# Three graph layers: where the sparse groups, the zeroing, the row stores and the chunk finishes stand between the dense products

## The edit

`groups_before` now spaces the 128 groups evenly from the 24th product to the 631st, one in about 4.78 products. The products with the identity that add a chunk's own rows stand in its last dense step in place of its first, and the first chunk waits for the rows tile by tile, in place of all of them. The rows are stored from ScalarE's queue in place of SyncE's. For the second and third layer GpSimd zeroes `acc`. VectorE multiplies and measures a chunk as soon as no window can touch it (chunks 0 to 10, between the last groups); two chunks are left for the end.

```diff
--- before.py
+++ after.py
@@ -21,8 +21,8 @@
 T1 = 320
 KB = 7
 NBUF = 4
-LEAD = 40
-PACE = 5
+LEAD = 24
+TAIL = 6
 QSTEP = 9
 KT = 8
 KR = 3
@@ -92,8 +92,10 @@
     DM = NCH * NT
     assert NT % KB == 0 and T1 % P in (0, 64) and T1 <= 3 * P and WA <= 512 * NCH and GT % GRP == 0 and NP_ % 512 == P
 
+    final_after = [-(-(-(-(512 * (c + 1) + E - N) // P) - T1) // GRP) - 1 for c in range(NCH)]
+
     def groups_before(d):
-        return max(0, min(GQ, int((d - LEAD) / PACE) + 1)) if d >= LEAD else 0
+        return min(GQ, (d - LEAD) * (GQ - 1) // (DM - TAIL - LEAD) + 1) if d >= LEAD else 0
 
     kv_tab = nc.dram_tensor("kv_tab", (N * R, 2 * D), F32, kind="Internal").ap()
     a_tab = nc.dram_tensor("a_tab", (NCH * NP_ * 512, 1), F32, kind="Internal").ap()
@@ -272,8 +274,8 @@
                              "deg_ready", "root_ready", "dinv_ready"))
         var_ready, std_ready, stat_done, shift_ready, y_set, xb_ready, den_turned, den_wide = (
             sem(n) for n in ("var_ready", "std_ready", "stat_done", "shift_ready", "y_set", "xb_ready", "den_turned", "den_wide"))
-        x1_turned, x1T_ready, rows_done, hrow_ready, acc_set, tab_complete = (
-            sem(n) for n in ("x1_turned", "x1T_ready", "rows_done", "hrow_ready", "acc_set", "tab_complete"))
+        x1_turned, x1T_ready, rows_done, hrow_ready, acc_set = (
+            sem(n) for n in ("x1_turned", "x1T_ready", "rows_done", "hrow_ready", "acc_set"))
         rows_saved = sem("rows_saved")
         src_ready = sem("src_ready")
         a_in = [sem(f"a_in{k}") for k in range(NBUF)]
@@ -432,24 +434,10 @@
                 n0 = b % (NT // KB) * KB
                 sp.dma_start(abuf[B % NBUF], a_chunks[c, :, n0:n0 + KB, :]).then_inc(a_in[B % NBUF], 16)
 
+            sp.wait_ge(cells_saved, 16 * T1)
+            sp.wait_ge(types_done, NT)
             for l in range(3):
-                if l:
-                    for b in range(NBUF):
-                        a_block(l, b)
-                for c, (c0, cw) in enumerate(CH):
-                    sp.wait_ge(hrow_ready, NCH * l + c + 1)
-                    rows, tiles = min(cw, N - c0), cw // P
-                    if rows == cw:
-                        sp.dma_start(h_tab[l][c0:c0 + rows, :].rearrange("(i p) f -> p i f", p=P),
-                                     xr[:, c0 // P:c0 // P + tiles, :]).then_inc(rows_saved, 16)
-                    else:
-                        assert tiles == 1
-                        sp.dma_start(h_tab[l][c0:N, :], xr[0:rows, c0 // P, :]).then_inc(rows_saved, 16)
-                sp.wait_ge(rows_saved, 16 * NCH * (l + 1))
-                sp.sem_inc(tab_complete, 1)
-                if l == 0:
-                    sp.wait_ge(cells_saved, 16 * T1)
-                for b in range(NBUF if l else 0, NBLK):
+                for b in range(NBLK):
                     a_block(l, b)
             for c, (c0, cw) in enumerate(CH):
                 sp.wait_ge(out_ready, c0 // P + cw // P)
@@ -531,7 +519,11 @@
                 scatter(t)
 
             for l in range(3):
-                pool.wait_ge(tab_complete, l + 1)
+                if l:
+                    for c, (c0, cw) in enumerate(CH):
+                        pool.wait_ge(rows_done, NCH * l + c + 1)
+                        G.memset(acc[:, c0:c0 + cw], 0.0).then_inc(acc_set, 1)
+                pool.wait_ge(rows_saved, 16 * NCH * (l + 1))
 
                 if l == 0:
                     pool.wait_ge(src_ready, 1)
@@ -728,6 +720,15 @@
                 act.wait_ge(x1_turned, c + 1)
                 S.activation(hd[:, c0:c0 + cw], bank[2 + c % 2][:, 0:cw], ACT.Copy).then_inc(x1T_ready, 1)
             for l in range(3):
+                for c, (c0, cw) in enumerate(CH):
+                    act.wait_ge(hrow_ready, NCH * l + c + 1)
+                    rows, tiles = min(cw, N - c0), cw // P
+                    if rows == cw:
+                        act.dma_start(h_tab[l][c0:c0 + rows, :].rearrange("(i p) f -> p i f", p=P),
+                                      xr[:, c0 // P:c0 // P + tiles, :]).then_inc(rows_saved, 16)
+                    else:
+                        assert tiles == 1
+                        act.dma_start(h_tab[l][c0:N, :], xr[0:rows, c0 // P, :]).then_inc(rows_saved, 16)
 
                 act.wait_ge(dense_added, NCH * l + 1)
                 if l:
@@ -980,6 +981,26 @@
             for l in range(3):
                 pe.wait_ge(win_added, GT * l)
                 fm, ready = (hd, x1T_ready) if l == 0 else (acc, act_ready)
+
+                def dense(k, n):
+
+                    c = DCH[k]
+                    o_, cw = bank[4 + (NCH * l + k) % 4], dcols(c)
+                    B = NBLK * l + (NT * k + n) // KB
+                    if n == 0 and NCH * l + k >= 4:
+                        pe.wait_ge(dense_added, NCH * l + k - 3)
+                    if n == 0 and k == 4:
+                        pe.wait_ge(aux_ready, l + 1)
+                    if n % KB == 0:
+                        pe.wait_ge(a_in[B % NBUF], 16 * (B // NBUF + 1))
+                    if n == NT - 1:
+                        for m in range(c * 4, min(NT, c * 4 + 4)):
+                            M.matmul(o_[:, (m - 4 * c) * P:(m - 4 * c + 1) * P], xr[:, m, :], ident[:, :],
+                                     start=False, stop=False)
+                    mm = M.matmul(o_[:, 0:cw], xr[:, n, :], abuf[B % NBUF][:, n % KB, 0:cw], start=n == 0, stop=n == NT - 1)
+                    if n % KB == KB - 1:
+                        mm.then_inc(a_used, 1)
+
                 for c, (c0, cw) in enumerate(CH):
                     pe.wait_ge(ready, NCH * max(0, l - 1) + c + 1)
                     if c >= 4:
@@ -988,26 +1009,12 @@
                         last = M.matmul(bank[c % 4][:, t * P:(t + 1) * P], fm[:, c0 + t * P:c0 + (t + 1) * P], wg[:, l, :],
                                         start=True, stop=True)
                     last.then_inc(rows_done, 1)
-                pe.wait_ge(hrow_ready, NCH * (l + 1))
                 q = 0
-                for k, c in enumerate(DCH):
-                    o_, cw = bank[4 + (NCH * l + k) % 4], dcols(c)
-                    if NCH * l + k >= 4:
-                        pe.wait_ge(dense_added, NCH * l + k - 3)
-                    if k == 4:
-                        pe.wait_ge(aux_ready, l + 1)
-                    own = range(c * 4, min(NT, c * 4 + 4))
+                for k in range(NCH):
                     for n in range(NT):
-                        B = NBLK * l + (NT * k + n) // KB
-                        if n % KB == 0:
-                            pe.wait_ge(a_in[B % NBUF], 16 * (B // NBUF + 1))
-                        mm = M.matmul(o_[:, 0:cw], xr[:, n, :], abuf[B % NBUF][:, n % KB, 0:cw], start=n == 0, stop=n == NT - 1)
-                        if n % KB == KB - 1:
-                            mm.then_inc(a_used, 1)
-                        if n == 0:
-                            for m in own:
-                                M.matmul(o_[:, (m - 4 * c) * P:(m - 4 * c + 1) * P], xr[:, m, :], ident[:, :],
-                                         start=False, stop=False)
+                        if k == 0 and n % 4 == 0:
+                            pe.wait_ge(hrow_ready, NCH * l + n // 4 + 1)
+                        dense(k, n)
                         while q < groups_before(NT * k + n + 1):
                             sums(l, q)
                             q += 1
@@ -1469,7 +1476,8 @@
                         dve.wait_ge(rows_saved, 16 * NCH * l)
                     V.tensor_tensor(xr[:, n0:n1, :], bank[c % 4][:, 0:cw].rearrange("p (t f) -> p t f", f=D),
                                     nodec[:, n0:n1, H:H + 1].to_broadcast([P, n1 - n0, D]), ALU.mult).then_inc(hrow_ready, 1)
-                    V.memset(acc[:, c0:c0 + cw], 0.0).then_inc(acc_set, 1)
+                    if l == 0:
+                        V.memset(acc[:, c0:c0 + cw], 0.0).then_inc(acc_set, 1)
                 dve.wait_ge(acc_set, NCH * (l + 1))
 
                 def weigh(q, s):
@@ -1510,10 +1518,17 @@
                     V.tensor_tensor(w_, w_, bank[q % NG][:, s * P:(s + 1) * P], ALU.add).then_inc(win_added, 1)
                     return W + 1
 
+                def finish(c):
+
+                    c0, cw = CH[c]
+                    dl.link(V.tensor_tensor(acc[:, c0:c0 + cw], acc[:, c0:c0 + cw], big[:, c0:c0 + cw], ALU.mult))
+                    dl.link(V.bn_stats(bst[:, c, :], acc[:, c0:min(c0 + cw, N)]))
+
                 for q in range(2):
                     for s in range(GRP):
                         weigh(q, s)
                 k = a = 0
+                left = [c for c in range(NCH) if c != DCH[-1]] + [DCH[-1]]
                 for q in range(GQ):
                     while k < NCH and groups_before(NT * (k + 1)) <= q:
                         add_dense(k, q * GRP)
@@ -1530,6 +1545,10 @@
                         for _ in range(2):
                             add_aux(a)
```

(10 more changed lines are left out.)

## The computation

```python
def gcn_conv(x, W, b, src, dst, ew, num_nodes):
    h = x @ W
    deg = segment_sum(ew, dst)
    dinv = where(deg > 0, rsqrt(deg), 0.0)
    norm = dinv[src] * ew * dinv[dst]
    return segment_sum(h[src] * norm[:, None], dst) + b

def batch_norm(x, gamma, beta):           # mean and variance over all nodes
    return (x - mu) * rsqrt(var + EPS) * gamma + beta

h = relu(batch_norm(gcn_conv(h, W1, b1, ...)))
h = relu(batch_norm(gcn_conv(h, W2, b2, ...)))
h = batch_norm(gcn_conv(h, W3, b3, ...))
```

## Baseline

| what | us |
|---|---|
| median of 3 runs | 4273.8 (4273.2 to 4280.07) |
| the profiled execution | 4267.15 |
| its span | 4264.7 |
| second layer: `h = x @ W` starts | 2761.15 |
| second layer: first dense product starts | 2777.44 |
| busy: TensorE, VectorE, GpSimd | 3509.2, 2409.9, 2613.6 |

### Profiler output for the unedited kernel

How to read it: one execution, slowest core, us unless ns; L and a number is a source line. 1 busy time by engine, 2 the same in 40 slices (tenths; PEclk the granted TensorE clock), 3 DMA queues, 4 the chain that set the end, 5 groups by cost and what they waited for, 6 DMA issues and landing times.

```text
span 4264.7 us, 57749 instructions
## 1 busy us (share of the span) xinstructions
PE 3509.2 (82%) x17006; PEld 2438.1 (57%) x17006; DVE 2409.9 (57%) x8286; ACT 1139.0 (27%) x2513; POOL 2613.6 (61%) x2737
## 2 busy tenths in 40 slices
PE   3788588888886666663899999699999969999993
PEld 3566577778786666642455555455555545555552
DVE  3555477877776565676255444545544454554446
ACT  1222478787776656514000000000000000000001
POOL 0000476666677777787577777467677746777772
PEclk9899788888887878786899999799999979999996
DMA  7999677787743333301787888488788848878871
GB/s 198 303 405 414 245 278 286 267 290 265 281 140 87 94 87 93 103 12 31 310 296 291 304 295 302 173 302 299 284 303 296 302 160 319 295 294 295 301 280 49
DMA packets 273376, 1026.64 MB, mean 241 GB/s; under 512 B 66086, under 2 KB 126021, under 8 KB 234160
## 3 DMA queue, kind: packets, MB, share of 16 engines
q1 hardware_dynamic: 157760, 714.07, 45.3%
q0 software_dynamic: 103792, 266.94, 19.2%
q10 hardware_dynamic: 11520, 41.95, 2.6%
HBM read 797.16 MB, written 225.58 MB: 240 GB/s over the span
## 4 chain that ended last, share of the span: by engine, by line
PE 59%; POOL 17%; DMA 7%; issue 7%; DVE 7%; SPq 2%; ACT 1%; POOLq 0%; DVEq 0%; ACTq 0%
PE bank L1004 38%; POOL arena L519 8%; PE bank L976 8%; POOL a_tab L499 7%; PE bank L844 4%; PE bank L859 3%; DMA arena<-in_edge_weight 3%; PE bank L862 3%; DMA kv_tab<-stage 2%; POOL stage L544 1%; PE bank L1009 1%; SPq L371 1%; DVE nodes L1542 1%; DVE sums L1541 1%; DMA blk_d<-oh 1%
## 5 line engine op out<-in xcount | busy, mean ns | idle before, releaser
L544 POOL DMA_INDIRECT stage<-h_tab,earr x1536 | 1453.1, 946 | 704.7 <-issue 361.8
L1004 PE MATMUL bank<-arena,xr 128*128 128x512 f32 (+1 forms) x3822 | 1692.7, 589 | 37.1 <-DMA arena<-a_tab 31.1
L1004 PEld LDWEIGHTS bank<-arena,xr 128*128 128x128 f32 x3822 | 697.5, 191 | 749.9 <-issue 743.6
L519 POOL DMA_INDIRECT arena<-kv_tab,idxr x832 | 801.1, 963 | 355.7 <-issue 241.5
L1510 DVE TENSOR_TENSOR sums<-sums,bank 128x128 f32 x1536 | 432.2, 281 | 806.0 <-PE bank L976 800.0
L1481 DVE TENSOR_SCALAR oh<-iota_j,earr 128x128 f32<-128x128 f32 x1536 | 585.8, 384 | 87.7 <-DVE sums L1501 44.4
L699 ACT ACTIVATE rs<-mv,epsc 128x49 f32<-128x49 f32 (+1 forms) x6 | 1.9, 316 | 2115.3 <-DVE mv L1544 2013.5
L976 PEld LDWEIGHTS bank<-oh,stage 128*128 128x128 f32 x3072 | 409.2, 196 | 234.3 <-issue 188.1
L844 PE MATMUL bank<-xr,arena 128*128 x3328 | 420.1, 284 | 75.4 <-DVE arena L1206 45.8
L976 PE MATMUL bank<-oh,stage 128*128 128x128 f32 x3072 | 421.1, 282 | 51.3 <-DMA stage<-h_tab,earr 41.9
L844 PEld LDWEIGHTS bank<-xr,arena 128*128 128x128 f32 x3328 | 400.1, 199 | 80.1 <-issue 78.9
(11 more groups left out here) (216 smaller groups left out, 2941.3 us busy)
## 6 DMA issues: line engine op xcount, KB each, us to landing
arena<-a_tab SPq DMA_DIRECT2D x273, 1792.0 KB
a_tab<-stage SPq DMA_DIRECT2D x60, 1792.0 KB
a_tab<-sums POOLq DMA_DIRECT2D x31, 1792.0 KB, 13.0
kv_tab<-stage SPq DMA_DIRECT2D x48, 768.0 KB, 10.4
arena<-rel_d SPq DMA_DIRECT2D x52, 512.0 KB, 15.4
stage<-h_tab,earr POOLq DMA_INDIRECT x1536
arena<-key_d ACTq DMA_DIRECT2D x40, 512.0 KB, 10.7
arena<-in_edge_weight ACTq DMA_DIRECT2D x40, 512.0 KB, 16.2
```

What stands on the lines that cost most here:

```text
L519: G.indirect_dma_start(kv[b % 3][:, t, :], None, kv_tab, bass.IndirectOffsetOnAxis(idxr[:, b % 3, t:t + 1], 0))\
L544: G.indirect_dma_start(gring[:, (q % NG) * GRP + s, :], None, h_tab[l], bass.IndirectOffsetOnAxis(src_i[:, t:t + 1], 0)).then_inc(row_land ...
L1004: mm = M.matmul(o_[:, 0:cw], xr[:, n, :], abuf[B % NBUF][:, n % KB, 0:cw], start=n == 0, stop=n == NT - 1)
```

## A guess before measuring

TensorE was taken to set the pace inside layers, GpSimd's gathers their ends. Savings of 44 us at each of two joints and 36 us at the end gave 4150 us; less a few microseconds' gain, 4156 us, between 4135 and 4190 us.

## Measured

Change in run time: -2.3%.

| | before | after |
|---|---|---|
| median, us | 4276.93 (4 runs, 4273.2 to 4330.56) | 4173.28 (4 runs, 4169.88 to 4179.52) |
| profiled execution, us | 4267.15 | 4169.88 |
| its span, us | 4264.7 | 4168.0 |
| busy: TensorE, VectorE, GpSimd, us | 3509.2, 2409.9, 2613.6 | 3509.2, 2377.9, 2628.0 |

The ratio after to before on record is 0.9774, with a 95% interval of 0.976 to 0.9787. It is not the quotient of the two medians above (0.9758): these four runs of before, one of them at 4330.56 us, lie somewhat high. Seven further runs of before, taken with the experiments, have a median of 4269.96 us (4268.4 to 4279.04), and 4173.28 us is 0.9774 of that: some 97 us were saved, as the two spans show too.

What follows compares the result with a forecast made beforehand.

Steps and rivals of the forecast that it cites:

- Behind the last product: Between layers, last dense product to next first one: 65 us become 7 + 14 = 21 us, 44 us saved at each of two joints.
- the 30 + 16 - 3 us: Third layer's end: 30 us of waiting groups and 16 us of chunks become 7 + 3 us, 36 us saved.
- Inside the layer: Eight groups between dense products cost TensorE 7 us; a layer takes TensorE about 671 us, GpSimd 642 us, so GpSimd keeps up.
- The rows of the next layer: After the batch norm, before the next dense product: about 8 us of rows, where rows and zeroing took 16.3 us.
- The sum: Whole kernel: 44 us at each of two joints and 36 us at the end, 124 us saved, or 4150 us.
- The way to the other side: Gathers landing late beside dense blocks stop TensorE 0.4 us in each of 384 groups, 154 us, about 4300 us; slower 0.03.
- The fear that chunks between the last groups would crowd VectorE: In a layer's last groups, chunks crowd VectorE; a few microseconds taken off for this and late gathers together.

## Looking back

### Why the prediction was nearly right, and where it was not

**The outcome and its main cause.** The change saved some 97 us: 4173.28 us, against a median of 4269.96 us in seven runs of the kernel before, a ratio of 0.9774. Two parts carry it, in nearly equal shares: the gathers and the chunk ends no longer stand behind a layer's last dense product. With the groups alone put back to their old places the kernel took 4218.69 us (0.9874), with the finishing of the chunks alone put back to the end 4221.74 us (0.9879): 45 us and 48 us. With the zeroing alone given back to VectorE it took 4178.56 us, 5 us more, which is not told from nothing. A third, small part is the wait of 3.0 us for VectorE's last rows at each joint, which is gone; by the program the start tile by tile took it away, and it stayed away when VectorE zeroed again. The parts add up to the whole within a few microseconds. The row stores from ScalarE's queue, the tile-by-tile start and the new place of the identity products were not tried alone.

**Behind the last product: right.** The forecast said that eight groups at GpSimd's pace, thirteen chunks, zeroing and rows make 65 us between two layers, and that about 14 us of it would remain. 65.5 us became 18.2 us, 4 us more than forecast (see the rows below), and the end of the third layer shrank from 92.6 to 49.5 us, by 43 us, the 30 + 16 - 3 us that had been foreseen. The chain of waits at neither joint, nor at the end, has a gather in it any more.

**Inside the layer: the step that failed.** The forecast put a layer's products at about 671 us for TensorE, "with some 10 us of waits as now", so that the eight groups would cost only their own 7 us. Both the work and the waits were off. A layer's work at full clock is 588 wide products of 0.859 us, 49 narrower ones of 0.753 us, and 0.89 us for each of 128 groups and for each four of the 49 identity products, 667 us in all. The old waits, by the same sum without eight groups (660 us), were 5 to 6 us, and the new ones 11 to 14 us. So the waits did not stay as they were: the dense stretches grew by 14 us each, 42 us in place of 21.

The reason is VectorE. In 40 groups of a layer it adds two blocks of four single columns beside its one-hot tiles and windows, which takes 5.44 us a group. The old spacing left 5.18 us for it, already too little; the new one leaves 5.0 us, and the forecast compared that with GpSimd's 5.0 us and TensorE's work, and never with VectorE's. The added shortage, 0.18 us in each of 40 groups, is by estimate 7 us a layer, which is what the waits grew by. With one block a group, over 80 groups, the same additions left dense stretches of 667 to 669 us, TensorE's work nearly alone, and 4144.01 us (0.9698): 29 us below the change.

**The rows of the next layer: too short.** They were put at about 8 us, since VectorE would no longer zero and the dense products would start with the first rows. But in TensorE's program all thirteen chunks of `x @ W` stand ahead of the first dense product, and TensorE ran them in 13.3 us before and in 12.9 us after. The rows before and then after (start, length, engine, line, operation, tiles, idle before it):

```profile
2761.15 13.31 PE L988 MATMUL bank<-wg,sums 128*128 128x128 f32 x98 [20.79 <-ACT sums L739]
2777.44 1.02 PE L1004 MATMUL bank<-arena,xr 128*128 128x448 f32 x2 [2.98 <-DVE xr L1470]
```

```profile
2730.94 12.86 PE L1009 MATMUL bank<-wg,sums 128*128 128x128 f32 x98 [5.46 <-ACT sums L740]
2743.63 16.70 PE L1000 MATMUL bank<-arena,xr 128*128 128x448 f32 x44
```

Only the wait of 2.98 us could go, and it went. A chunk took 0.89 us at a granted clock of 1.00 (2735 to 2743 us), and the first two took 1.8 and 1.7 us: the clock was at 0.50 from 2728 to 2734 us, after TensorE had had no work since 2725.5 us. So the rows took nearly 5 us more than forecast at each of two joints; the addition, the two chunks and the batch norm took about half a us less than the 6 us they were put at.

**The sum.** 124 us were added up and about 97 us came in the spans: 21 us went to waits for VectorE, over 7 us to the two joints, and 1 us came back before the first layer. Only about 6 us had been taken off, for late gathers and for VectorE crowded by chunks, and of these 0.8 us came. That the time still fell between 4135 and 4190 us is the width of the range, and in that part luck.

**The way to the other side.** It was to be gathers that land late, 0.4 us in each of 384 groups. A step did become up to 0.4 us too long, but in 120 groups and for VectorE; for a gather TensorE waited once in the three layers, 0.8 us. GpSimd kept up, as forecast (its 128 groups of 5.0 us are 640 us, not the 642 us written there): in the first layer it issued one gather in the last 20 us of products (2705 to 2725 us). The fear that chunks between the last groups would crowd VectorE came to nothing too: TensorE was busy for all of 2685 to 2725 us, and putting the chunks at the end changed the dense stretches by 0.3 us at most.

### What to carry to other kernels

When work is spread more densely between the products of the engine that sets the pace, compare the new step with the time per step of every engine that takes part, in each stretch with its own extra work, and count start to start, with the gaps. The Trainium skill, on the page "Perfetto Trace Analysis", in the section "Identifying the Most-Contended Engine", names the engine of the highest occupancy as the one to optimize first (with measures of its own for TensorE). Here TensorE had it (133.6 of 140 us), but what held it up was VectorE, at 59%, and relieving VectorE gave 29 us: a busy share says little about a chain of small dependent operations. What ends a stage in a row (groups, chunk ends, zeroing) can mostly move into the stage, where an engine has time to spare; here the two large parts were worth 45 and 48 us, and they added up.

### What was not expected of the hardware

One gather landed 7.75 us after its issue while dense blocks streamed and the DMA engines were busy for 0.81 of the time (3500 to 3515 us), against 3.90 us behind the last product of the kernel before, where the DMA engines were busy for a fifth of the time; the ring of four groups hid all but 0.8 us of it:

```profile
3504.09 7.75 DMA stage<-h_tab,earr
...
3511.89 1.16 PE bank L977 x8
```

An addition of one column kept VectorE busy for 0.16 us, but a block of four cost 1.55 us with the gap before it, 0.39 us for each. VectorE stood still for 0.51 us before each such block and for 0.43 us between the second one and the next one-hot tile.
